# Loading the spread base blocks of a triangular solve in two transfers instead of one

## The edit

Lb is loaded by two DMA commands of 256 KB (rows 0 to 7 and rows 8 to 15 of each block, 2 KB for a partition each) in place of one of 512 KB (4 KB for a partition). Each has its own semaphore. GpSimd waits for the first ahead of column 0 and for the second ahead of column 8. The order of the steps of a turn stays.

```diff
--- before.py
+++ after.py
@@ -839,7 +839,7 @@
         silu_done = sem("silu_done")
         tanh_done = sem("tanh_done")
         base_stored = sem("base_stored")
-        base_loaded = sem("base_loaded")
+        base_loaded = [sem(f"base_loaded{i}") for i in range(2)]
         diag_done = sem("diag_done")
         lc_done = sem("lc_done")
         masked = sem("masked")
@@ -980,8 +980,10 @@
                 sp.wait_ge(base_stored, stored)
                 wait(sp, solve_done, solved)
                 row = SB * G * SB
-                sp.dma_start(Lb[:].rearrange("p i c t -> p (i c t)"),
-                             bass.AP(base_d.tensor, 0, [[row, P // 8], [0, 8], [1, row]])).then_inc(base_loaded, 16)
+                for part in range(2):
+                    sp.dma_start(Lb[:, part * SB // 2:(part + 1) * SB // 2].rearrange("p i c t -> p (i c t)"),
+                                 bass.AP(base_d.tensor, part * row // 2, [[row, P // 8], [0, 8], [1, row // 2]]))\
+                      .then_inc(base_loaded[part], 16)
 
             oT = oT_d.rearrange("(b h) p t -> b p h t", b=B)
 
@@ -1152,8 +1154,8 @@
                         d = 4 if s > STEPS // 2 else 3
                         for i in range(*SOLVE_AT[s]):
                             k = 2 * i
-                            if i == 0:
-                                pool.wait_ge(base_loaded, at(16, d + 1))
+                            if i % (SB // 2) == 0:
+                                pool.wait_ge(base_loaded[i // (SB // 2)], at(16, d + 1))
                             wait(pool, solve_done, at(SOLVE_PER, d, k))
                             pool.tensor_tensor(prods[:, :, i + 1:], Lb[:, i, :, i + 1:],
                                                Tc[:, :, i:i + 1].to_broadcast([P, G, SB - 1 - i]), ALU.mult)\
```

## What the kernel has to compute

```python
q = silu(conv(x @ Wq)); k = silu(conv(x @ Wk)) * DK ** -0.5; v = silu(conv(x @ Wv))
def step(S, inps):                       # one token after the other
    qt, kt, vt, at, bt = inps
    err = einsum('bhvk,bhk->bhv', S, kt) - vt
    S = at[..., None, None] * S - bt[..., None, None] * (err[..., None] * kt[:, :, None, :])
    return (S, einsum('bhvk,bhk->bhv', S, qt))
o = (layernorm(oT) * ln_w + ln_b) * sigmoid(x @ Wg)
return x + o @ Wo + experts(layernorm(x))
```

## The kernel as it stood

| | us |
|---|---|
| median of 3 runs (lowest to highest) | 3481.83 (3479.11 to 3482.67) |
| the profiled execution's own time | 3482.47 |
| its span | 3480.9 |
| PE busy | 3426.1 (98%) |
| DVE busy | 2353.1 (68%) |
| ACT busy | 2348.0 (67%) |
| POOL busy | 1921.0 (55%) |

### Profiler output for the unedited kernel

One profiled execution on the slowest core, in us unless ns is written; L12 is line 12 of the kernel. 1 busy time (PEld: TensorE's weight loads), 2 busy tenths in 40 slices (PEclk: granted clock), 3 DMA queues, 4 the chain that ended last, 5 costly groups with the idle time before them and its releaser, 6 DMA issues. The chain is left out here.

```text
span 3480.9 us, 105791 instructions
## 1 busy us (share of the span) xinstructions
PE 3426.1 (98%) x32308; PEld 2900.5 (83%) x32308; DVE 2353.1 (68%) x5785; ACT 2348.0 (67%) x6448; POOL 1921.0 (55%) x4905
## 2 busy tenths in 40 slices
PE   8999989999999999999999999999999999999999
PEld 6788768888888888888888888888888888877887
DVE  6656557777777777777777777777777777742222
ACT  4443367777777777777777777777777777752111
POOL 3333256666666666666666666666666666653000
PEclk9999999999999999999999999999999999999999
DMA  8654433333333333333543333333333333444443
GB/s 306 232 179 165 168 93 78 81 79 85 83 90 78 81 79 86 82 78 80 152 108 85 78 78 81 80 86 81 78 81 78 84 88 88 124 140 132 144 145 105
DMA packets 427674, 375.83 MB, mean 108 GB/s; under 512 B 191984, under 2 KB 323056, under 8 KB 421248
## 3 DMA queue, kind: packets, MB, share of 16 engines
q1 hardware_dynamic: 424000, 362.46, 39.0%
q0 software_dynamic: 2080, 6.82, 0.5%
q10 hardware_dynamic: 1056, 0.02, 0.0%
HBM read 292.62 MB, written 76.58 MB: 106 GB/s over the span
## 5 line engine op out<-in xcount | busy, mean ns | idle before, releaser
L1332 DVE SCALAR_TENSOR_TENSOR conv<-bank,tap,conv 128x512 f32<-128x512 f32 x1152 | 854.6, 742 | 57.0 <-ACT conv L1468 47.0
L1158 POOL TENSOR_TENSOR prods<-Lb,Tc 128x60 f32<-128x60 f32 (+14 forms) x1920 | 482.3, 251 | 622.0 <-DMA Lb<-base_d 486.7
L1540 PE MATMUL bank<-hx_hi,w_lo 128*128 128x512 f32 x1536 | 652.1, 425 | 11.1 <-DVE Tnb L1294 11.1
L1540 PE MATMUL bank<-hx_hi,w_hi 128*128 128x512 f32 x1536 | 655.7, 427 | 0.8 <-DVE conv L1332 0.8
L1540 PE MATMUL bank<-hx_lo,w_hi 128*128 128x512 f32 x1536 | 637.1, 415 | 0.0
L1165 POOL TENSOR_TENSOR Tc<-Tc,prods 128x56 f32<-128x56 f32 (+13 forms) x1792 | 462.3, 258 | 140.3
L1540 PEld LDWEIGHTS bank<-hx_hi,w_lo 128*128 128x128 f32 x1536 | 292.3, 190 | 43.2 <-DVE Tnb L1294 12.4
L1540 PEld LDWEIGHTS bank<-hx_hi,w_hi 128*128 128x128 f32 x1536 | 293.1, 191 | 29.3 <-DVE conv L1332 0.9
L1540 PEld LDWEIGHTS bank<-hx_lo,w_hi 128*128 128x128 f32 x1536 | 292.4, 190 | 29.9
L1286 DVE SCALAR_TENSOR_TENSOR S<-S,gamma,bank 128x128 f32<-128x128 f32 x480 | 166.0, 346 | 191.8 <-PE bank L1653 186.1
L1273 DVE SCALAR_TENSOR_TENSOR R<-bank,scale_c,v_rows 128x128 f32<-128x128 f32 x480 | 164.1, 342 | 189.0 <-PE bank L1629 188.9
(11 more groups left out here) (211 smaller groups left out, 8833.9 us busy)
## 6 DMA issues: line engine op xcount, KB each, us to landing
Lb<-base_d SPq DMA_DIRECT2D x128, 512.0 KB, 4.8
gamma<-gamma_d SPq DMA_DIRECT2D x128, 258.0 KB, 4.3
alpha<-alpha_d SPq DMA_DIRECT2D x128, 256.0 KB, 3.2
oT_d<-oG SPq DMA_DIRECT2D x128, 256.0 KB
gu_raw<-in_gate_up SPq DMA_DIRECT2D x16, 1408.0 KB, 6.4
o_raw<-oT_d SPq DMA_DIRECT2D x13, 1024.0 KB, 6.9
w_raw<-oT_d SPq DMA_DIRECT2D x12, 1024.0 KB, 6.8
dn_raw<-in_down SPq DMA_DIRECT2D x44, 256.0 KB, 6.7
```

Source lines behind the costliest of these rows:

```text
L1158: pool.tensor_tensor(prods[:, :, i + 1:], Lb[:, i, :, i + 1:], Tc[:, :, i:i + 1].to_broadcast([P, G, SB - 1 - i]), ALU.mult)\
L1332: dve.scalar_tensor_tensor(out=conv[i][:, to], in0=PJ[PJ_OF[g][i]][:], scalar=tap[:, i, j + 1:j + 2], in1=conv[i][:, to], op0=ALU.mult, op ...
L1540: last = pe.matmul(dst, a[:, i, k], b[:, k], start=(j == 0), stop=(j == 3 * KC - 1))
```

## Measured

New time over old: 0.9981, so close to no change.

The changed kernel takes 3474.57 us (median of 20 runs, 3470.83 to 3478.51); the kernel before, run beside it, takes 3481.24 us (20 runs, 3476.88 to 3484.72). The ratio is 0.9981 with an interval of 0.9975 to 0.9987: 6.7 us less by the medians, between 4.5 and 8.7 by the interval. The profiled execution of the changed kernel took 3471.32 us, its span 3469.7 us.

What follows compares the result with a forecast made beforehand. TensorE was taken to bound the heads stage, with GpSimd's loop the path in the first three turns. Three turns at 1.2 us give 3.6 us: 3481.8 less 3.6 is 3478.2 us, range 3474.5 to 3483.

Steps and rivals of the forecast that it cites:

- Where the gain would arise: Heads stage: only in the first three turns, where TensorE waits 11.1 us in three waits for Tnb; none in steady turns.
- What one early start is worth: GpSimd's solve in a turn: begins at most 1.6 us sooner, about 1.2 us with the other half in flight.
- That the second half is there in time: GpSimd's ninth column, 5.7 us after the first: second half, issued about 0.6 us after the first, should be there.
- Three turns at 1.2 us, 3.6 us: Start of the heads stage: three turns each gain 1.2 us from the earlier solve, 3.6 us in all.
- From the start of the fourth turn on nothing changes: Heads stage from the fourth turn: no further gain, as the fourth load is already behind a busy TensorE.
- The strongest way to the other side: Steady turns: queued loads delayed, second half late, TensorE waits; 0.1 us in each of 128 turns, 3494 us; slower: chance 0.04.

## Review

### Why the prediction was right in its direction and short in its size

The main cause of the measured 6.7 us (4.5 to 8.7) is the start of the heads stage. By the fifth turn the changed kernel had gained 5.4 us over the kernel before, counted from the issue of the first load, the last step that the change cannot touch. With the split in the first four turns alone it was 5.1 us, and with the split in all turns but those 1.0 us, which is the size of the spread: from that issue to the fifth turn's transpose it took 88.0 and 88.3 us in the two kernels with the early start, and 92.3, 93.3 and 94.0 us in three kernels without it, one execution of each. Of the 5.4 us, 3.5 come from the solve beginning sooner and 1.8 from the two turns behind, mostly because TensorE's clock no longer falls after a wait.

The forecast was 3.6 us less, a little over half of what was measured. That 3474.57 us still lies inside its range, 0.07 us above the lower end, is luck: the range was not drawn for a second effect.

- **Where the gain would arise: right.** The forecast put it into the first turns, where TensorE waits for the transposed result of the solve, and not into the steady ones. TensorE was busy 1799.22 of 1800 us between 1200 and 3000 us before and 1799.19 after. GpSimd stood idle for the load 486.7 us in all before and 305.8 us after: 181 us of waiting taken away from an engine that was not the bound, for at most about 2 us of the kernel's time.
- **What one early start is worth: right.** At most 1.6 us, about 1.2 us, was said; column 0 began 4.69 us after the load's issue before and 3.37 us after, 1.3 us sooner. Two transfers both awaited ahead of column 0 gave 4.50 us and no gain in time (ratio 1.0003, 0.9993 to 1.0012). So the early start did it, and not two commands in flight. The Trainium skill, "DMA: Bandwidth & Descriptors", section "Anatomy of one DMA — SWDGE (gpsimd) path", gives a DMA that GpSimd issues a fixed cost of about 2 us besides its bytes. This load is issued by SyncE, and for it the trace agrees in kind: half the bytes did not halve the time to landing, which went from 4.8 to 3.6 us.
- **That the second half is there in time: right.** Column 8 followed column 0 by 5.7 to 5.9 us before and by 5.8 to 5.9 us after, and waited for nothing.
- **Three turns at 1.2 us, 3.6 us: right.** Take the transpose of the solve's result (Tnb<-TTb, once a turn) as the mark. From the first load's issue the first came 1.20 us sooner, and the two behind it made another 2.33 us, together 3.5 us. With the split in the first four turns alone the third came 48.89 us after that issue, with the full change 48.90 us; in four kernels without the early start it came after 51.6 to 52.8 us.
- **"From the start of the fourth turn on nothing changes": wrong, and this is the missing part.** Between the third and the fifth transpose another 1.83 us were gained. Before, TensorE waited 2.37 us there and then ran at a granted clock down to 0.67 in a stretch of 4 us, which is a mixture of its two levels of 1.2 and 2.4 GHz; 128x512 products followed each other every 0.43 instead of 0.23 us. After, the wait is 1.19 us and the clock stays at 1.00; it was so in both kernels with the early start in these turns, and in none of the three that neither had it nor filled the wait. With the load left whole and the wait filled with eight products whose result nobody reads, the clock stayed at 1.00 and these two turns took 39.34 instead of 40.88 us: 1.5 us come from the clock. The rest of the 1.8 us, 0.3 us, goes with the fifth load: where it was split, the fifth transpose followed the fourth by 21.49 and 21.50 us, where it was not, by 21.77 and 21.80 us; how it acts was not followed. The forecast had counted the wait only by its own length, although the profile before already showed the low clock behind it. Its reason for stopping at three, that the fourth load is already behind a busy TensorE, held only while that clock was low: with the wait filled and the load whole, VectorE waited 1.09 us for the fourth result of the solve, and the fourth transpose came 18.74 us after the third, against 17.56 us with the change.
- **The strongest way to the other side did not occur.** It was that shorter rows and a second command delay the loads behind them, so that TensorE waits in the steady turns. 128 more DMA commands and shorter rows delayed nothing that TensorE waits for; the second command added some 0.6 us to SyncE's issuing in each turn, and the steady turns did not get longer.

What stays open is about a microsecond, between the 5.4 us of the start and the 6.7 us of the medians; the interval of 4.5 to 8.7 us allows it to be nothing. The split in all turns but the first four took 2.4 us less than before, with an interval from 5.6 less to 0.7 more. One thing does differ in the steady turns: with the early start GpSimd's power of the variance is hardly ever late any more. Waits of VectorE, 600 to 2900 us, before:

```profile
DVE on L1318 <- POOL hrstd L1186: 7.4, 15, 1.2
```

After, this line is gone from the same stretch. But TensorE waited only 0.5 us in all for what VectorE makes of it, from 600 us to the end, in both kernels, so nothing of size is shown to come from there. The drift between the two profiled executions (3.8 us between the 9th and the 117th transpose) is in part one of TensorE's pace: 128x512 products in a row came every 231.45 ns before and every 230.77 ns after. Over that distance this makes 1.4 us for the 2053 products that follow another such one, and would make 3.5 us if all 5186 ran so. The pace does not follow the load, since it was 231.43 ns with the split in all but the first four turns and 230.89 ns with both halves awaited ahead of column 0. Why it differs stays open.

### What to carry to other kernels

A load that a sequential solve consumes in order can be cut so that the solve begins on its first part. It pays only in the turns in which that solve bounds the kernel, so count those turns, here the first three or four of 128, before pricing the cut. Where the bounding engine is TensorE and it waits, price the wait by its length and by the granted clock in the stretch behind it: here shortening a wait by 1.2 us returned another 1.5 us of clock. Look at several executions for that, since the same wait is not followed by the low clock every time.

### What the runs showed of the hardware

- At TensorE's third wait for the transposed result of the solve, waits of 2.04, 2.37 and 2.44 us in three kernels were followed by the low clock, and waits of 1.19 and 1.43 us in two others were not. Products on constants that nobody reads, run in the wait, kept the clock up. The length of one wait does not decide it, though. One turn earlier a wait of 2.40 us (in the kernel that fills the third wait) was followed by the low clock, and one of 2.06 us (with both halves awaited) was not. At the wait near 425 us, for the copy kT of ScalarE, the low clock followed 2.80, 3.24 and 3.49 us and did not follow 2.85, 2.91 and 3.47 us.
- In this kernel the low clock cost time only where TensorE was the bound. At the third wait it cost 1.5 us; one turn earlier, where GpSimd's loop is the bound, the turn took 18.57 us with it and 18.61 us without. The Trainium skill, "TensorE: Matmul & The Clock Gate", section "HAM oscillation — how this bites in real kernels", describes a kernel that pays for the clock again and again because it waits for a DMA, about 3 to 5 us each time, between bursts of products. The trace agrees in kind, with single waits, and with shorter ones: 2.04 to 2.44 us were followed by the low clock here.
- Executions of one kernel differ by up to 10 us, and part of that has a place. Near the end of the heads stage, in the middle of a group of small products, TensorE stood still with nothing that released it in the profile, for 6.7 us before, 6.2 us after and 5.1 us with both halves awaited, and for only 1.7, 1.7 and 2.0 us in the three others. Waits of TensorE, 600 us to the end, before, and with the split in all but the first four turns:

```profile
PE bank L1597 <- issue: 6.7, 1, 6.7
```

```profile
PE bank L1605 <- issue: 1.7, 1, 1.7
```

It does not follow the load, and one look at each kernel cannot tell whether it belongs to a kernel or to an execution. With a change of 0.2% such a place alone can hide or double the effect in a pair of spans, which is why the turns of the first stretch were compared one by one.
